# Second half's normalised tokens kept in DRAM as bf16 rows and read back by transposing DMAs

**Profile.** The page is one execution under the profiler, slowest core; times in us unless marked ns, Lnnn a source line. Parts: engine busy times, 40 slices in busy tenths (PEclk is TensorE's granted clock), DMA queues, the critical chain, the costliest instruction groups (busy, mean ns, idle before and its releaser), DMA issues.

```text
span 1180.1 us, 20044 instructions; the slowest of 8 cores (1156.7 to 1180.1 us)
## 1 busy us (share of the span) xinstructions
PE 1097.7 (93%) x5580; PEld 520.3 (44%) x5662; DVE 792.0 (67%) x1251; ACT 453.5 (38%) x1016; POOL 379.4 (32%) x426
## 2 busy tenths in 40 slices
PE   4899968998989999799899998999999999999997
PEld 2444433443434555344344444555544444444443
DVE  5568855675664559685555563888888459777944
ACT  5655412322225875437777754555510000000000
POOL 0011122433332333221111112556535454442444
PEclk9999998999999999989999999999999999999999
DMA  9599598999989867669999978864446999744685
GB/s 255 123 216 243 102 183 194 209 173 206 202 184 229 201 144 171 161 146 191 211 232 215 232 164 205 224 129 91 126 152 222 293 220 229 153 107 144 203 270 161
DMA packets 99418, 221.65 MB, mean 188 GB/s; under 512 B 10224, under 2 KB 23536, under 8 KB 96496
## 3 DMA queue, kind: packets, MB, share of 16 engines
q1 hardware_dynamic: 71664, 153.25, 41.9%
q0 software_dynamic: 27648, 67.12, 37.5%
HBM read 249.66 MB, written 37.78 MB: 244 GB/s over the span
## 4 chain that ended last, share of the span: by engine, by line
PE 51%; DMA 20%; DVE 9%; issue 9%; SPq 3%; POOL 3%; ACT 3%; DVEq 1%; POOLq 0%; ACTq 0%
PE mm L951 20%; PE mm L1010 7%; PE sc L1010 6%; PE mm L1060 4%; PE sc L1060 4%; DMA BA<-wf 3%; DMA wfq<-BB 3%; DMA xn<-S 3%; PE tr L1010 3%; PE av L1010 3%; POOL G L1832 2%; DMA KV<-x 2%; PE tr L1060 2%; DMA G<-xr 2%; DMA G<-wf 1%
## 5 line engine op out<-in xcount | busy, mean ns | idle before, releaser
L951 PE MATMUL mm<-R,W 128*128 128x512 bf16 x2021 | 454.1, 382 | 3.6 <-DMA W<-wq 1.3
L951 PEld LDWEIGHTS mm<-R,W 128*128 128x128 f16 x2048 | 198.3, 98 | 232.3 <-issue 9.1
L1705 ACT ACTIVATE G<-sc,nmax 128x128 f16<-128x128 f32 x256 | 90.4, 367 | 108.8 <-DVE nmax L1374 108.8
L1010 PE MATMUL mm<-R,W 128*128 128x512 bf16 x532 | 123.2, 383 | 4.7 <-ACT KV L1653 2.8
L1815 POOL TENSOR_TENSOR G<-G,rsum 128x512 f16<-128x512 f16 x64 | 68.7, 1074 | 155.7 <-DVE rsum L1383 150.0
L1845 POOL TENSOR_TENSOR KV<-KV,G 128x512 f32<-128x512 f32 x51 | 67.1, 1315 | 97.2 <-DVE G L1485 69.8
L1010 PE MATMUL sc<-R,W 128*128 128x512 bf16 x401 | 91.8, 379 | 1.2 <-DVE W L1273 0.4
L1724 ACT ACTIVATE G<-sc 128x512 f32<-128x512 f32 x6 | 3.6, 597 | 214.2 <-PE sc L1060 214.2
L1010 PEld LDWEIGHTS mm<-R,W 128*128 128x128 f16 x544 | 53.2, 98 | 69.1 <-issue 7.5
L1411 DVE TENSOR_TENSOR G<-G,BB 128x512 f32<-128x512 f32 x64 | 60.3, 942 | 33.4 <-POOL G L1832 33.1
L1797 POOL DMA_DIRECT2D W<-wk x52 | 28.0, 539 | 147.1 <-PE av L1010 43.2
(11 more groups left out here) (188 smaller groups left out, 1648.3 us busy)
## 6 DMA issues: line engine op xcount, KB each, us to landing
W<-wfq SPq DMA_DIRECT2D x56, 512.0 KB, 5.2
KV<-xr SPq DMA_DIRECT2D x68, 256.0 KB, 5.4
KV<-x SPq DMA_DIRECT2D x16, 1024.0 KB, 11.7
W<-wq POOLq DMA_DIRECT2D x32, 512.0 KB, 10.3
W<-wo POOLq DMA_DIRECT2D x32, 512.0 KB, 7.7
G<-wf SPq DMA_DIRECT2D x30, 512.0 KB, 8.1
W<-wv POOLq DMA_DIRECT2D x54, 256.0 KB, 8.5
W<-wk POOLq DMA_DIRECT2D x52, 256.0 KB, 8.2
```

Source lines behind the costliest of these rows:

```text
L951: m = e.matmul(mm[mm_bank(n)][:], wt, mov, start=(c == 0), stop=(c == KC - 1))
L1010: last_ = e.matmul(bank, factor(h, r, kind)[:, c * 128:(c + 1) * 128], mov, start=(c == 0 and m in (1, 2, 5)), stop=(c == 7), skip_group_c ...
L1705: m = e.activation(Abuf[b % 3][:, j * 128:(j + 1) * 128], sc[b % 2][:, j * 128:(j + 1) * 128], AF.Exp, bias=nmax[:, n % 4, j:j + 1], accum ...
```

**Old kernel.**

| | us |
|---|---|
| time, median of 3 runs | 1188.96 |
| lowest and highest run | 1183.8, 1189.11 |
| span of the profiled execution, slowest core | 1180.1 |
| spans of the other cores | 1156.7 to 1176.1 |
| TensorE busy | 1097.7 (93%) |
| VectorE busy | 792.0 (67%) |
| ScalarE busy | 453.5 (38%) |
| GpSimd busy | 379.4 (32%) |
| DMA, share of 16 engines | 41.9% hardware queue, 37.5% software queue |

**Reference program.**

```python
def _layernorm(x, axis=-1, eps=1e-5):
    m = jnp.mean(x, axis=axis, keepdims=True)
    v = jnp.var(x, axis=axis, keepdims=True)
    return (x - m) / jnp.sqrt(v + eps)

# x (2, 8192, 2048), all weights (2048, 2048), 16 heads of 128
xn = _layernorm(x, axis=-1)

# attention: the heads of one token attend to each other
q = (xn @ wq.T).reshape(b, s, H, HD); k = (xn @ wk.T).reshape(b, s, H, HD); v = (xn @ wv.T).reshape(b, s, H, HD)
q = apply_rope(q, inv_freq); k = apply_rope(k, inv_freq)
scores = jnp.einsum('bshd,bstd->bsht', q, k) / jnp.sqrt(jnp.float32(HD))
attn = jnp.einsum('bsht,bstd->bshd', jax.nn.softmax(scores, axis=-1), v)
a = attn.reshape(b, s, HIDDEN) @ wo.T

# second branch: ternary weights, 8-bit tokens
w_scale = jnp.maximum(jnp.mean(jnp.abs(weight)), 1e-06)
w_quant = jnp.clip(_ste_round(weight / w_scale), -1.0, 1.0)
a_scale = jnp.clip(jnp.max(jnp.abs(xn), axis=-1, keepdims=True), 1e-08, None)
x_quant = jnp.clip(_ste_round(xn * (Q_MAX / a_scale)), -Q_MAX, Q_MAX)
y = jnp.einsum('bsi,oi->bso', x_quant, w_quant) * (w_scale * (a_scale / Q_MAX))
return x + a + y
```

**Change tried.** The rows that ScalarE has normalised for the maxima (half 1, in the KV buffer) are now also stored to DRAM, cast to bf16, by eight DMAs of the GpSimd queue, each two groups after its row block was normalised (`keep_rows`). Four transposing DMAs of the SyncE queue read them back into the token buffer: one early in half 0's K stage, three at the points where `xn_load` stood. The 32 second loads, the GpSimd subtractions, the VectorE multiplications, the 24 stores and two broadcast row loads go. The first K outputs and the first three weight pieces now wait for the row stores. The first twelve absolute sums start four products later and are 3.5 products apart, not 4.

```diff
--- before.py
+++ after.py
@@ -217,7 +217,7 @@
 
 
 NKEYS, NEARLY = 12, 24
-SUM_AT = [first(0, SK) + 8 + 4 * p for p in range(NKEYS)]
+SUM_AT = [first(0, SK) + 12 + (7 * p) // 2 for p in range(NKEYS)]
 SUM_AT += [first(0, SV) + 3 + (9 * p) // 2 for p in range(NEARLY - NKEYS)]
 SUM_AT += [first(1, SQ) + 3 + (3 * p) // 2 for p in range(32 - NEARLY)]
 WS_SLOT = 15
@@ -239,8 +239,8 @@
 J_ORDER = (1, 0, 2, 3)
 
 FACTOR_AT = {n + 1: k for n, k in QUANTISED.items()}
-XN_AT = {first(0, SK) + 5 + 3 * i: i for i in range(16)}
-XN_AT.update({first(0, SV) + 2 + 3 * i: 16 + i for i in range(16)})
+
+TURN_AT = first(0, SK) + 2
 
 X1, X6, X7 = range(3)
 TOKENS_AT = {first(0, SQ) + 20 + q: (0, q // 4, q % 4) for q in range(12)}
@@ -274,6 +274,7 @@
 EXP_AT = {at(h, 2 * NQ - 1, (6, 7)[b]): (h, b) for h in range(2) for b in range(2)}
 PEAK0_AT = {6 + 2 * k: k for k in range(8)}
 MOM_AT = {10 + (5 * k) // 2: 8 + k for k in range(8)}
+KEEP_AT = {n + 2: a for n, a in MOM_AT.items()}
 PEAK1_AT = {12 + (5 * k) // 2: 8 + k for k in range(8)}
 
 
@@ -292,13 +293,13 @@
     identh_in = nc.dram_tensor("identh", [128, 128], F16, kind="ExternalInput").ap()
     mask_in = nc.dram_tensor("maskc", [128, 128], BF16, kind="ExternalInput").ap()
     out_d = nc.dram_tensor("out", [NOB, 4, 128, 512], F32, kind="ExternalOutput").ap()
-    xn1_d = nc.dram_tensor("xn1", [3, 128, 4096], TOKENS, kind="Internal").ap()
+    xn1_d = nc.dram_tensor("xn1", [HALF, D], TOKENS, kind="Internal").ap()
     a0_d = nc.dram_tensor("a0", [3, 128, 4096], BF16, kind="Internal").ap()
     wfq_d = nc.dram_tensor("wfq", [NPROD, 128, 1024], BF16, kind="Internal").ap()
 
 
     rows_d = nc.dram_tensor("rows", [4 * T], F32, kind="Internal").ap()
-    NEGMEAN, RSTD, QFACTOR, YSCALE = range(4)
+    NEGMEAN, _, QFACTOR, YSCALE = range(4)
 
     st = ExitStack()
     st.__enter__()
@@ -358,11 +359,6 @@
 
 
     KVx = KVf.rearrange("p (b k c) -> p b k c", k=2, c=256)
-    xt = [KVx[:, 2 * i:2 * i + 2, 1, :] for i in range(8)]
-    xt += [b.rearrange("p (b c) -> p b c", c=256)
-           for b in (BA[:, 0:512], BB[:, 0:512], S[:, 512:1024])]
-    xstage = [KV[:].bitcast(TOKENS)[:, (16 + i) * 1024 + 512:(17 + i) * 1024] for i in range(4)]
-    xstage += [S[:, 256:512].bitcast(TOKENS), G[:, 3072:3328].bitcast(TOKENS)]
     wf_keys = [KVx[:, 20 + 4 * i:24 + 4 * i, 1, :] for i in range(3)]
     wf_early = [G[:, 1024 * (i + 1):1024 * (i + 2)] for i in range(2)]
 
...
@@ -506,17 +499,6 @@
             return d_wf[5 + p % 4], 16 * ((p - NEARLY) // 4 + 1)
         return d_wf[5 + p % 2], 16 * ((32 - NEARLY) // 4 + (p - 32) // 2 + 1)
 
-    def xt_at(i):
-
-        return i % 8 if i < 16 else 8 + (i - 16) % 3
-
-    def xt_in(i):
-        return d_xt[xt_at(i)], 16 * (i // 8 + 1 if i < 16 else (i - 16) // 3 + 1)
-
-    def stage_at(i):
-
-        return i % 4 if i < 16 else 4 + i % 2
-
     def piece_src(p):
         if p < 32:
             ob, part = p // 2, p % 2
@@ -648,32 +630,17 @@
             e.dma_start(out=buf[:], in_=rows_d[at:at + HALF].unsqueeze(0).to_broadcast([128, HALF])
                         ).then_inc(key, 16)
 
-        def xt_load(i):
-            if i == 16:
-                e.wait_ge(g_xn, 16)
-            elif i == 17:
-                e.wait_ge(v_xn, 16)
-            elif i >= 19:
-                e.wait_ge(v_xn, i - 2)
-            elif 8 <= i < 16:
-                e.wait_ge(v_xn, i - 7)
-            e.dma_start(out=xt[xt_at(i)], in_=xr_in[i % 16, 2 + i // 16].rearrange(
-                "p (b c) -> p b c", c=256)).then_inc(xt_in(i)[0], 16)
-
-        def xn_store(i):
-
-            j = i - 8
-            e.wait_ge(v_xn, i + 1)
-            e.dma_start(out=xn1_d[j // 8, :, (j % 8) * 512:(j % 8 + 1) * 512],
-                        in_=xstage[stage_at(i)]).then_inc(d_xs[stage_at(i)], 16)
-
         def xn_load(k):
 
-            for key in d_xs[0:4] if k == 0 else d_xs[4:6]:
-                e.wait_ge(key, 32 if k == 0 else 64 * k)
-            e.wait_ge(p_mm, at(0, 2 * NQ - 1, (1, 6, 7)[k]) + 1)
-            e.dma_start(out=R16[2][:, k * 4096:(k + 1) * 4096], in_=xn1_d[k]
-                        ).then_inc(d_xl[k], 16)
+            t, half = ((0, 1), (1, 0), (1, 1), (0, 0))[k]
+            for key in d_xs[4 * t:4 * t + 4]:
+                e.wait_ge(key, 16)
+            if k < 3:
+                e.wait_ge(p_mm, at(0, 2 * NQ - 1, (1, 6, 7)[k]) + 1)
+            e.dma_start(out=R16[2][:, k * 4096:(k + 1) * 4096].rearrange(
+                "p (c n) -> p c n", n=512),
+                in_=xn1_d[t * 512:(t + 1) * 512, half * 1024:(half + 1) * 1024],
+                transpose=True).then_inc(d_xl[k], 16)
 
         def mixed_store(k):
 
@@ -691,7 +658,10 @@
 
         def piece_load(p):
             if p < 3:
+
                 e.wait_ge(v_pk[1], 8)
+                for key in d_xs[5:8]:
+                    e.wait_ge(key, 16)
             elif p < NKEYS:
                 e.wait_ge(a_wa, p - 2)
             elif p in (NKEYS, NKEYS + 1):
@@ -701,8 +671,6 @@
             elif p == NEARLY:
 
                 e.wait_ge(a_wa, NEARLY)
-            elif p == NEARLY + 1:
-                e.wait_ge(v_xn, 32)
             elif p in (NEARLY + 2, NEARLY + 3):
 
                 for key in (v_k22, v_k11):
@@ -794,24 +762,13 @@
         for n in range(first(0, SQ) + 20, first(0, SO)):
             if n == 28:
                 store_cols(0)
-                e.wait_ge(d_cols[0], 64)
-                load_row(BA, NEGMEAN, 1, d_BA)
-                load_row(BB, RSTD, 1, d_BB)
             if n == 30:
                 e.wait_ge(v_pk[1], 8)
-                for i in range(8):
-                    xt_load(i)
                 store_cols(1)
                 for p in range(3):
                     piece_load(p)
-            if n in XN_AT and XN_AT[n] < 8:
-                xt_load(XN_AT[n] + 8)
-            if n in XN_AT and 15 <= XN_AT[n] < 29:
-                i = XN_AT[n]
-                for k in (16, 17, 18) if i == 15 else (i + 3,):
-                    xt_load(k)
-            if n in XN_AT and XN_AT[n] >= 8:
-                xn_store(XN_AT[n])
+            if n == TURN_AT:
+                xn_load(3)
             if n == at(0, 2 * NQ - 1, 1):
                 xn_load(0)
             if n == last(0, SK) - 3:
@@ -848,6 +805,7 @@
                 mixed_load(0)
             if n == at(1, 2 * NQ - 1, 5):
 
+                e.wait_ge(d_cols[0], 64)
                 e.wait_ge(d_cols[1], 64)
                 load_row(BA, NEGMEAN, 0, d_BA)
                 e.wait_ge(d_q[0], 16 * 16)
@@ -936,7 +894,7 @@
                 if (h, stg_, ob) == (1, SQ, 0):
 
                     if c == 0 and t == 0:
-                        e.wait_ge(v_xn, 8)
+                        e.wait_ge(d_xl[3], 16)
                     elif c == 8 and t == 0:
                         e.wait_ge(d_xl[0], 16)
                     elif c % 8 == 0:
@@ -1208,18 +1166,6 @@
             e.wait_ge(v_col, 6)
             e.transpose(colsT[:, 32:64], cols[:, 32:64]).then_inc(v_ct, 1)
 
-        def normalise_tile(i):
-            e.wait_ge(g_xn, i + 1)
-            e.wait_ge(d_BB, 16)
-            if 12 <= i < 16:
-                e.wait_ge(d_xs[stage_at(i)], 16)
-            elif i >= 18:
-                e.wait_ge(d_xs[stage_at(i)], 16 * ((i - 16) // 2))
-            to = xn(1, i, 0) if i < 8 else xstage[stage_at(i)]
-            e.tensor_tensor(to.rearrange("p (b c) -> p b c", c=256), xt[xt_at(i)],
-                            BB[:, i // 16 * 512:i // 16 * 512 + 512].rearrange(
-                                "p (b c) -> p b c", c=256), ALU.mult).then_inc(v_xn, 1)
-
         def all_sums():
             e.wait_ge(a_wa, 32)
             e.tensor_reduce(wacc[:, 32:33], wacc[:, 0:32], axis=AX.X, op=ALU.add
@@ -1284,10 +1230,7 @@
                 return
             e.wait_ge(p_mm, n + 1)
             if r == NQ and h == 0 and m in (6, 7):
-                e.wait_ge(v_xn, 16)
                 e.wait_ge(a_wa, NKEYS)
-                for key in d_xs[0:4]:
-                    e.wait_ge(key, 32)
             if m == 5:
                 e.wait_ge(a_k5, of + 1)
                 e.tensor_tensor(fb, A, fb, ALU.add).then_inc(v_ke, 1)
@@ -1302,6 +1245,9 @@
                 e.wait_ge(v_kf, of + 1)
                 if r == 0:
                     e.wait_ge(*((v_pk[1], 8) if h == 0 else (p_av, NBATCH)))
+                if r == 0 and h == 0:
+                    for key in d_xs:
+                        e.wait_ge(key, 16)
                 e.tensor_tensor(kv_out(h, r, 1, 1), bgu(B), bgu(fb), ALU.add).then_inc(v_k22, 1)
             else:
                 e.tensor_tensor(kv_out(h, r, 0, 0), bgu(A), bgu(fb), ALU.add).then_inc(v_k11, 1)
@@ -1325,11 +1271,6 @@
             if b >= 1:
 
                 e.wait_ge(d_q[j], 16 * b * (2 if j < 2 else 1))
-            elif k == 0:
-                e.wait_ge(d_BB, 16)
-                e.wait_ge(v_xn, 32)
-                for key in d_xs[4:6]:
-                    e.wait_ge(key, 128)
```

(35 more changed lines are left out.)

**Effect.** The edit cost 1.6% of the run time.

| | before | after |
|---|---|---|
| time, median, us | 1186.38 | 1202.06 |
| ratio to before, 95% interval | | 1.0162 [1.0096, 1.0227] |
| span of the profiled slowest core, us | 1180.1 | 1200.2 |
| spans of all cores, us | 1156.7 to 1180.1 | 1173.2 to 1200.2 |
| VectorE busy, us | 792.0 | 754.1 |

The kernel became slower by 1.6%, although VectorE and GpSimd do some 40 us less each.

The account below looks back on a forecast made before the run. TensorE was taken to bound half 0's K and V stages. Regaining 16 + 5 = 21 us, less 5 us of charges, left 16 us, or 1173; the forecast was 1172 us, range 1156 to 1191.

Parts of the forecast that it names:

- the price of the read-back: Transposing 1 MB loads priced from a plain load's 11.7 us; 2 to 4 us charged at half 1's Q switch.
- The rival that was named: Transposing loads at a third of plain rate, 35 us each; 25 us stand at half 1's switch; 1196 us; slower 0.16.
- The gain that was forecast: Half 0's K and V stages: TensorE losses of 16 us (140-190 us) and 5 us (290-330 us) go almost whole.
- late factors: From 290 to 330 us VectorE was late with the factors, 4.8 us, waiting for the tile buffers' stores.
- The later sums: Half 0's K stage: first sum about 7 us later, no tile loads ahead of its piece, helping regain 16 us.
- The casting stores: Eight stores fall into a stage with busy DMA and can delay the first K outputs, some 1 to 2 us.

**Why the prediction was wrong.**

**The cause.** The forecast was 1172 us and the measured time is 1202.06, because the four 1 MB read-backs transpose while casting weight loads run beside them: the transposing loads land late there, and so do the weights. With the same four loads made plain, and nothing else changed, the kernel took 1168.68 us, 0.9884 [0.9837, 0.9932] of before, against 1.0162 [1.0096, 1.0227] for the change.

**The step that failed** is the price of the read-back. The prediction had no row for a transposing load, took a plain 1 MB load's 11.7 us in its place, charged 2 to 4 us at the switch to half 1's Q stage and nothing for the early load in half 0's K stage or for the weights beside it. In the changed kernel the loads land in 32.6 us (median). TensorE stands 24.3 us for one at the switch, and 13.0 us in the K stage for a weight sum whose weights came 28.6 us after their issue. With only the early load made plain the time was 1.0020 [0.9976, 1.0064] of before. So by the differences of the ratios the early one costs about 17 us and the three at the switch about 16, each good to some 8 or 9 us: 33 us in place of 2 to 4.

**The rival that was named came true in size, not in its reason.** The prediction named 1196 us if transposing loads ran at a third of the plain rate, 35 us each, with a wait of about 25 us at the switch and late weights, and gave 0.16 to a slower kernel. The loads' 32.6 us and the wait of 24.3 us fit. But behind the last store, with nothing beside it, such a load took 6.0 us and a plain one 5.6. The Trainium skill, Advanced Engine Details and Errata, section X-Bar Transpose (TRN2), says that transposing DMAs are as fast as regular ones. The traces agree for a load alone; beside casting loads they do not (20.5 us against 9.2 beside four, 33.8 against 12.3 beside eight), and there the measurement decides.

**How 6 us become 40** is shown for the transposing load, and for the weights only that it happens. Beside four casting loads (1 MB of fp32 each) the transposing load took 20.5 us and a plain one 9.2; beside eight, 33.8 and 12.3, and it landed 1.4 to 1.7 us after the last of the eight on every core. In the K stage, where weight loads are issued every few microseconds, it took 37.2 to 52.8 us on the eight cores. With the weight loads held back until it had landed it took 13.2 to 14.7 us on all of them, so there it is the weight loads that make it late. That kernel was no faster (1.0194 [1.0137, 1.0250] of before), since the weights were then the late ones, and at the switch they ran beside the other transposing loads: TensorE stood 26.0 us for a Wq load.

**Why the weights are late stays open.** In the K stage they took 23.1 us (median) beside the transposing load and 11.3 beside a plain one. The eight casting loads added behind the last store were hardly later beside a transposing load than beside a plain one: the last of them landed after 28.0 us against 28.6 on the slowest core, and after 26.2 to 28.8 us against 21.4 to 28.8 on all eight. No run separates the cast from the queue that issues it, or has a plain weight stream in the stage: beside four plain loads of the ScalarE queue the transposing load took 19.0 us, nearly the 20.5 us of four casting ones.

**The gain that was forecast did come, where nothing transposed.** The prediction expected 16 us back between 140 and 190 us and 5 us between 290 and 330 us. With plain read-backs TensorE ran 233 and 187 matmuls there, against 154 and 160 before, so both holes closed whole. In the changed kernel the later one closed as well (183 matmuls), and the first stayed open with another cause: VectorE waiting 19.3 us for a weight load, in place of ScalarE waiting 16.9 us for its first weight piece. By the ratio, 0.9884, the kernel with plain read-backs gained 14 us (8 to 19 by its interval), under the 21 us of the two holes. Of the 4.8 us that the prediction put down to late factors there, 3.4 us lie between 290 and 330 us. On core 2, the slowest both times, the first read-back at the switch was issued 24 us earlier (331.9 us in place of 356.3) and the span was 11 us shorter (1169.0 and 1180.1); what was lost behind the switch was not looked into.

**The later sums were credited with more than they do.** The prediction took the first hole to close by the later sums and the missing tile loads together. With the later sums alone the kernel took 0.9991 [0.9947, 1.0036] of before. The hole was gone on four of the eight cores, and on the slowest core ScalarE still waited 16.3 us for the piece (16.9 before). With the tile loads gone as well the hole was closed on all eight cores, as long as the read-backs were plain.

**The casting stores were charged 1 to 2 us and cost nothing that the trace shows.** They land in 19.1 us, nearly twice the 10.3 us of the weight load that served for their price, but with plain read-backs TensorE had no gap between 140 and 190 us, where the first K outputs wait for them.

**What to carry to other kernels.**

Price a DMA of a new kind in the company that it will have: its time alone says little. Two or three loads added behind the last store, beside copies of the traffic of the stage, gave a first size here (19.0 to 45.9 us in place of 6.0), but they did not show the late weights. The run that did was the kernel itself with the transposition left out.

To issue such a load far ahead of its use is not enough. The early one had some 200 us to land in and still cost about 17 us, through the weights beside it. Holding the weights back for it gained nothing either. A place where no weight stream runs was not tried.

When DMA share goes up and GB/s goes down in the same window, as 0.95 to 1.23 and 251 to 103 here, look at the kind of the transfers and not at their bytes.

**What the runs showed of the hardware.**

- A transposing load of 1 MB, 2-byte elements, from DRAM: 6.0 us alone (plain: 5.6), 20.5 us beside four casting loads (plain: 9.2), 33.8 us beside eight (plain: 12.3), 19.0 us beside four plain loads (plain: 18.1), 45.9 us beside eight casting and four plain ones (plain: 27.8). Its issue holds the SyncE queue meanwhile: 3.9 us alone and 29.4 us beside eight, against 0.7 us for a plain one.
- How the hardware shares its engines between the two kinds of load was not looked into. In the added loads the transposing load landed 1.4 to 2.3 us behind the last casting load beside it, on all eight cores, with four, with eight, and with eight and four plain ones. In the K stage it landed 3 to 9 us ahead of the last.
- In the new hole at the switch the granted clock was 0.61 on average between 360 and 390 us, with TensorE busy 5.6 of 30 us. Between 370 and 380 us, with no matmul at all, it was 0.50, the lower of the two levels (1.2 of 2.4 GHz). In the kernel with plain read-backs the window from 360 to 390 us has 1.00.
